# A decoder layer on one core: setup of the cross-attention moved into the steps of the last part of self-attention

### What does this kernel compute?

```python
x = x + attn(layernorm(x), wq, wk, wv, wo)             # 16 heads of 64, 512 positions each
x = x + xattn(layernorm(x), ctx, ctx, Wq, bq, ...)     # 16 heads of 8, 77 context positions
x = x + ffn(layernorm(x), ...)                         # 8 experts, 2 per token, and a shared one

def xattn(query, key, value, ...):
    Q, K, V = proj(query, Wq, bq), proj(key, Wk, bk), proj(value, Wv, bv)
    scores = einsum('bhqd,bhkd->bhqk', Q, K) / sqrt(8)
    thr = softplus(raw_thresholds)                     # one for each head
    scores = where(scores <= thr, -1e9, scores)
    out = einsum('bhqk,bhkd->bhqd', softmax(scores), V)
    return out.reshape(B, S, 128) @ Wo.T + bo
```

### What was edited?

The thresholds are made at the kernel's start, for all chunks at once (the host lays them out by chunk, and the 10 small products that spread them are gone). The keys of all batches, the expanded keys and the first batch's normalised tokens, queries, maxima and values are made in steps of the last part of self-attention: each engine has a list by step. The tensors for that lie where self-attention's tensors of the other parity, no longer read, lay; the projection banks of PSUM hold the products. The statistics of 12 of the 16 token tiles move to the part before (k = 20 on), those of two more to k = 3, their root comes at k = 6. The first half of the last output projection moves into k = 28. Of the loads, two groups and the spread context of the first two batches go out in the last part. The loops over the chunks are kept.

```diff
+                if part == PARTS - 1 and gl == 2:
+                    sp.wait_ge(ov_full, LAST)
+                    for name in EARLY_FIRST:
+                        sp.dma_start(t[name], t[f"{name}_in"]).then_inc(t["early_loaded"], 16)
+                if part == PARTS - 1 and gl == 3:
+                    for name in EARLY_REST:
+                        source = t["bo_in"].partition_broadcast(P) if name == "bo" else t[f"{name}_in"]
+                        sp.dma_start(t[name], source).then_inc(t["early_rest"], 16)
+                if part == PARTS - 1 and gl == 4:
+                    spread_context(sp, t, 0)
+                if part == PARTS - 1 and gl == 5:
+                    sp.dma_start(t["ctx_rep"][:, 1, :], t["head_row_in"]).then_inc(t["head_row_loaded"], 16)
+                if part == PARTS - 1 and gl == 7:
+                    sp.wait_ge(t["head_row_ready"], 1)
+                    spread_context(sp, t, 1)
...
+            def ahead_of_cross(k):
+                if k == 1:
+                    pool.wait_ge(ov_full, LAST)
+                    for s in range(2):
+                        pool.memset(t["vals_lo"][:, s, 0:HX, HD:D].bitcast(F32), 0.0)
+                        pool.memset(t["vals_lo"][:, s, HX:XC, 0:HD].bitcast(F32), 0.0).then_inc(t["zeros_ready"], 1)
+                elif k == 5:
+                    for n in range(2):
+                        pool.wait_ge(vals_written[n], PARTS * 16)
+                    pool.memset(t["neg_maxT"][:].bitcast(F32), 0.0).then_inc(t["rows_cleared"], 1)
+                elif k in (13, 15):
+                    pool.wait_ge(k_hi_ready, 1)
+                    expand_keys(pool, t, 0, (k - 13) // 2)
+                elif k in (17, 19):
+                    pool.wait_ge(k_split, 1)
+                    expand_keys(pool, t, 0, (k - 13) // 2)
+                elif k in (29, 30):
+                    expand_keys(pool, t, 1, k - 29)
+                elif k == 31:
+                    for i in range(len(V_CHUNKS)):
+                        values_low(pool, t, 0, i)
+                    expand_keys(pool, t, 1, 2)
+                    expand_keys(pool, t, 1, 3)
...
+            def ahead_of_cross(k):
+                if k == 6:
+                    root(act, t["work2"], root_wanted, root_ready, EARLY_TILES, 2)
+                elif k == 11:
+                    act.wait_ge(k_ready, 1)
+                    act.activation(t["k_hi"][:], t["k_all"][:], ACT.Copy).then_inc(k_hi_ready, 1)
+                elif k == 12:
+                    act.wait_ge(t["early_rest"], 16 * len(EARLY_REST))
+                    act.activation(t["xwq_hi"][:], t["xwqT"], ACT.Copy).then_inc(xw_hi_ready, 1)
+                elif k == 13:
+                    act.activation(t["ident_b"][:], ident[:], ACT.Copy)
+                    own_heads(0)
+                elif k == 14:
+                    act.wait_ge(xt_full, 1)
+                    act.activation(t["xnT2_hi"][:], pj[:, 1, :], ACT.Copy).then_inc(xt_hi_ready, 1)
+                elif k == 16:
+                    act.wait_ge(q_full, 1)
+                    act.activation(t["q2_hi"][:, 0, :], pj[:, 0, :], ACT.Identity, bias=t["xbias"][:, 0:1]).then_inc(t["q2_hi_ready"], 1)
+                elif k == 17:
+                    own_heads(1)
+                elif k == 20:
+                    act.wait_ge(t["head_row_loaded"], 16)
+                    act.activation(t["head_row_r"][:], t["ctx_rep"][:, 1, :], ACT.Copy).then_inc(t["head_row_ready"], 1)
+                elif k in (25, 26, 27):
+                    act.wait_ge(val_read, k - 24)
+                    values_high(act, t, 0, k - 25)
+            def own_heads(s):
+                act.activation(t["vals_hi"][:, s, 0:HX, HD:D], t["own_head"][:, 0:HX], ACT.Copy)
+                act.activation(t["vals_hi"][:, s, HX:XC, 0:HD], t["own_head"][:, HX:XC], ACT.Copy).then_inc(t["consts_ready"], 1)
...
+                elif k == 9:
+                    chain.wait()
+                    chain.link(dve.tensor_tensor(power, inverse, inverse, ALU.mult))
+                    dve.wait_ge(t["early_loaded"], 16 * len(EARLY_FIRST))
+                    dve.tensor_reduce(t["ctx_sum"][:], t["ctxT"], AX.X, ALU.add).then_inc(sum_ready, 1)
+                elif k == 10:
+                    chain.wait()
+                    chain.link(dve.tensor_tensor(power, power, var, ALU.mult))
+                elif k == 11:
+                    dve.wait_ge(first_full, 1)
+                    dve.tensor_scalar(t["k_all"][:].rearrange("p b k -> p (b k)"), pj[:, 0, 0:B * XK], t["xbias"][:, 1:2], None,
+                                      ALU.add).then_inc(k_ready, 1)
+                    dve.tensor_copy(t["v_sum"][:], pj[:, 0, B * XK:B * XK + B]).then_inc(k_ready, 1)
+                    chain.wait()
+                    chain.link(dve.tensor_scalar(power, power, -0.5, 1.5, ALU.mult, ALU.add))
+                elif k == 12:
+                    chain.wait()
+                    chain.link(dve.tensor_tensor(refined, inverse, power, ALU.mult))
+                elif k == 13:
+                    chain.wait()
+                    normalize_batch(dve, 0, x, t["moments2"], t["rstd2"], t["xn2"], t["xn2_ready"])
+                elif k == 14:
+                    dve.wait_ge(k_ready, 1)
+                    dve.wait_ge(k_hi_ready, 1)
+                    dve.tensor_tensor(t["k_lo"][:], t["k_all"][:], t["k_hi"][:].bitcast(F32), ALU.subtract).then_inc(k_split, 1)
+                    dve.wait_ge(xw_hi_ready, 1)
+                    dve.tensor_tensor(t["xwq_lo"][:], t["xwqT"], t["xwq_hi"][:].bitcast(F32), ALU.subtract).then_inc(xw_ready, 1)
+                elif k == 15:
+                    dve.wait_ge(xt_hi_ready, 1)
+                    dve.tensor_tensor(t["xnT2_lo"][:], pj[:, 1, :], t["xnT2_hi"][:].bitcast(F32),
+                                      ALU.subtract).then_inc(xt_ready, 1)
+                elif k == 17:
+                    dve.wait_ge(t["q2_hi_ready"], 1)
+                    dve.scalar_tensor_tensor(out=t["q2_lo"][:, 0, :], in0=pj[:, 0, :], scalar=t["xbias"][:, 0:1],
+                                             in1=t["q2_hi"][:, 0, :].bitcast(F32), op0=ALU.add, op1=ALU.subtract).then_inc(cut_read, 1)
+                elif k == 28:
+                    dve.wait_ge(row_full, 1)
+                    dve.wait_ge(t["rows_cleared"], 1)
+                    dve.tensor_copy(t["neg_maxT"][0:XH, 0, :], pj[0:XH, 0, :])
+                elif k == 29:
+                    normalize_batch(dve, 1, x, t["moments2"], t["rstd2"], t["xn2"], t["xn2_ready"])
+                for n in cuts_of(k - 1):
+                    i, heads = cuts[n]
+                    dve.wait_ge(cut_full, n + 1)
+                    dve.tensor_reduce(t["neg_max2"][:, i, heads.start:heads.stop],
+                                      pj[:, (n + 1) % 2, 0:len(heads) * XK].rearrange("p (h k) -> p h k", k=XK),
+                                      AX.X, ALU.max, negate=True).then_inc(cut_read, 1)
+                if k in (24, 25, 26):
+                    i = k - 24
+                    dve.wait_ge(val_full, i + 1)
+                    c = 0
+                    for r, js, _ in v_pieces(i):
+                        n = js.stop - js.start
+                        last = dve.tensor_tensor(t["vals2"][0:r, js], value_bank(i)[0:r, c * HD:(c + n) * HD]
+                                                 .rearrange("p (j d) -> p j d", d=HD), t["own_head"][0:r, js], ALU.mult)
+                        c += n
+                    last.then_inc(val_read, 1)
...
                     for n in range(PT // P):
-                        pe.wait_ge(attn_ready, target * HG + (n + 1) * (P // GT))
-                        for c in range(C // 2):
-                            last = pe.matmul(bank[:, n * D:(n + 1) * D], attn[:, c, n * P:(n + 1) * P], woT[:, c, :],
-                                             start=(c == 0), stop=(c == C // 2 - 1))
+                        last = output(bank, target, n)
                     last.then_inc(wo_full, 1)
                     return
                 last.then_inc(job_full, 1)
+            def output(bank, target, n):
+                pe.wait_ge(attn_ready, target * HG + (n + 1) * (P // GT))
+                for c in range(C // 2):
+                    last = pe.matmul(bank[:, n * D:(n + 1) * D], attn[:, c, n * P:(n + 1) * P], woT[:, c, :],
+                                     start=(c == 0), stop=(c == C // 2 - 1))
+                return last
+            def ahead_of_cross(k):
+                if k == 10:
+                    pe.wait_ge(t["early_loaded"], 16 * len(EARLY_FIRST))
+                    pe.wait_ge(v_ready, PARTS * (HG // 2))
+                    pe.wait_ge(sum_ready, 1)
+                    pe.matmul(pj[:, 0, 0:B * XK], t["xwkT"], t["ctxT"].rearrange("p b k -> p (b k)"), start=True, stop=True)
+                    pe.matmul(pj[:, 0, B * XK:B * XK + B], t["xwvT"], t["ctx_sum"][:], start=True, stop=True).then_inc(first_full, 1)
```

(146 more changed lines are left out.)

262 lines of the change are left out of this document (119 added, 143 removed).

### What does the profiler show before the change?

How to read it: one execution, slowest core, us unless ns; L and a number is a source line. 1 busy time by engine, 2 the same in 40 slices (tenths; PEclk the granted TensorE clock), 3 DMA queues, 4 the chain that set the end, 5 groups by cost and what they waited for, 6 DMA issues and landing times. The chain is left out here.

```text
span 842.3 us, 13146 instructions
## 1 busy us (share of the span) xinstructions
PE 769.8 (91%) x4460; PEld 573.6 (68%) x4468; DVE 600.8 (71%) x1388; ACT 441.2 (52%) x926; POOL 361.0 (43%) x295
## 2 busy tenths in 40 slices
PE   2599999999999999999999996798997879999998
PEld 2366676676776776766766555575664768888887
DVE  4779778698697797796885856678688655455554
ACT  3477556576576575675764544255556432222221
POOL 6055545555455455555454657258764130000000
PEclk9799999999999999999999995799998789999999
DMA  4331412402303214114023118100000000000000
GB/s 153 87 91 32 136 40 68 120 20 80 106 20 105 81 31 134 44 42 145 21 68 116 26 50 215 75 1 1 1 0 1 0 1 2 13 1 13 10 4 13
DMA packets 49714, 45.65 MB, mean 54 GB/s; under 512 B 14816, under 2 KB 46816, under 8 KB 49520
## 3 DMA queue, kind: packets, MB, share of 16 engines
q1 hardware_dynamic: 49648, 44.81, 18.8%
HBM read 18.58 MB, written 9.44 MB: 33 GB/s over the span
## 5 line engine op out<-in xcount | busy, mean ns | idle before, releaser
L347 POOL TENSOR_TENSOR p_sum<-p_sum,probs 128x512 f32<-128x512 f32 x128 | 163.8, 1280 | 178.3 <-ACT probs L391 175.2
L452 DVE TENSOR_REDUCE neg_max<-scores 128x1 fp32r<-128x512 f32 x256 | 170.6, 682 | 27.1 <-PE scores L610 26.0
L391 ACT ACTIVATE probs<-scoresT 128x512 f32<-128x512 f32 x256 | 147.7, 598 | 38.7 <-PE scoresT L652 34.9
L410 ACT ACTIVATE q_lo<-out_and_sum 1x128 fp32r<-1x128 f32 x256 | 68.4, 267 | 123.7 <-PE out_and_sum L617 121.5
L628 PE MATMUL out_and_sum<-probs,vals_self 128*64 128x256 f32 x1024 | 124.6, 385 | 0.0
L648 PE MATMUL scoresT<-qk 128*128 128x512 f32 x256 | 110.1, 430 | 0.1
L610 PE MATMUL scores<-qk 128*128 128x512 f32 x256 | 104.5, 409 | 4.2 <-DVE neg_max L452 3.8
L652 PE MATMUL scoresT<-q_lo,keys_ones 128*128 128x512 f32 x256 | 103.1, 403 | 5.2 <-ACT q_lo L410 5.2
L1336 DVE TENSOR_TENSOR hidden<-gate,u 128x512 f32<-128x512 f32 x72 | 49.4, 687 | 79.5 <-ACT gate L1311 79.5
L344 POOL TENSOR_TENSOR p_sum<-probs 128x512 f32<-128x512 f32 x64 | 81.9, 1280 | 56.3 <-ACT probs L391 54.5
L1311 ACT ACTIVATE gate<-g 128x512 f32<-128x512 f32 x72 | 42.9, 597 | 118.5 <-PE u L1427 118.5
(11 more groups left out here) (229 smaller groups left out, 1442.2 us busy)
## 6 DMA issues: line engine op xcount, KB each, us to landing
qk<-qk SPq DMA_DIRECT2D x128, 64.0 KB, 2.0
vals_across<-staged_vals SPq DMA_DIRECT2D x16, 512.0 KB, 3.0
keys_ones<-qk SPq DMA_DIRECT2D x128, 64.0 KB, 2.0
vals_self<-vals_across SPq DMA_DIRECT2D x64, 128.0 KB, 2.9
ctx_rep<-in_ctxT SPq DMA_DIRECT2D x4, 616.0 KB, 7.9
up<-in_up SPq DMA_DIRECT2D x2, 1024.0 KB, 6.7
x_res<-in_x SPq DMA_DIRECT2D x4, 256.0 KB, 3.7
down<-in_down SPq DMA_DIRECT2D x1, 1024.0 KB, 8.8
```

What stands on the lines that cost most here:

```text
L347: pool.tensor_tensor(total, total, probs[:, ml % PB, :], ALU.add)\
L391: act.activation(probs[:, ml % PB, :], st[:, ml % 2, :], ACT.Exp, scale=DH ** -0.5).then_inc(p_ready, 1)
L410: last = act.activation(row[:, b * P:(b + 1) * P], ov[GT * b:GT * b + 1, (gl + 1) % 2, 0:P], ACT.Copy)
L452: dve.tensor_reduce(neg_max[:, ml // KB % 4, ml % KB * GT:ml % KB * GT + 1], sc[:, ml % 2, :], AX.X, ALU.max, negate=True).then_inc(max_re ...
```

### What were the times without the change?

| what | before |
|---|---|
| median of 3 runs (lowest, highest) | 844.66 us (841.78 to 846.18) |
| the profiled execution: its time, its span | 844.13 us, 842.3 us |
| TensorE, VectorE, ScalarE, GpSimd busy | 91%, 71%, 52%, 43% of the span |
| cross-attention block starts (first transfers issued) | 506.97 us |
| its first chunk's product starts | 534.88 us |
| first product of the experts' block | 658.42 us |
| TensorE's granted clock, 510 to 535 us (1 is full speed) | 0.50 |

### What happened to the run time?

New time over old: 0.9869, so faster.

| what | before | after |
|---|---|---|
| median (lowest, highest) | 843.22 us of 4 (841.41, 846.18) | 831.44 us of 4 (831.05, 833.11) |
| ratio after / before, 95% interval | | 0.9869 (0.985 to 0.9887) |
| profiled execution: time, span | 844.13, 842.3 us | 833.11, 831.3 us |
| cross-attention block starts | 506.97 us | 522.98 us |
| its first chunk's product | 534.88 us | 523.28 us |

What follows compares the result with a forecast made beforehand. One serial chain, with TensorE at half clock, was taken to set the time before the first chunk's product; in the last part TensorE is full. Gain 28.2 - 10.3, about 18 us, giving 826.5 us, range 817 to 836.

Steps and rivals of the forecast that it cites:

- The removed head: Between self-attention's last addition and the first chunk's product: 28.2 us of serial chain leave the path.
- The added work: Last part of self-attention, where TensorE is full: the products moved in lengthen the steps by about 7.3 us.
- The waits across engines: Same steps: waits for root's tables, tokens, queries and maxima, estimated at 2 us; last steps hide about 1.
- GpSimd's tail: Behind GpSimd's last sum: key products and low values, up to 8.8 us, ending near 517 us.
- The start of the chunk loop and its clock should be as before: Cross-attention's chunk loop: its start and its clock were forecast unchanged; no size given.
- The rival of waits at nearly every step: Last part: engines wait 1.5 us at each of twenty steps, 30 us, about 849 us; slower by over 0.5%: 0.06.

### Why was the prediction right in direction and range, and too large in its gain?

**The removed head: right, and the main cause.** I forecast that 28.2 us between self-attention's last addition and the first chunk's product would leave the path. The first chunk's product followed the start of its block by 27.9 us before and by 0.3 after. This 27.6 us is the cause of the 11.8 us that the kernel gained (843.22 to 831.44 us): the steps of the last part, which took the work in, grew by 16.4 us and gave that much of it back.

**The added work: right as a sum.** I put TensorE's added products at 7.3 us: 3.3 for the trial products (which find the score maxima of the first batch), 2.0 for the values and 2 for the rest. In the trace they are about 7: 2.2 for the trial products (4,928 columns at 0.23 us for 512), 2.5 for the values, 0.7 for the queries, 0.7 for the keys, 0.8 for two sets of transposes. With each trial product issued twice the steps took 1.3 us more, a little over half the length of what was added.

**The waits across engines: the step that failed.** The prediction said "waits across engines (the root's two tables, tokens, queries, maxima) I estimate at 2, and the last steps, without scores, hide about 1". The steps grew by 16.4 us; without the 7 of work and the 1.9 of output projection that was only moved in, 7.5 us are waits and what follows from them, against 2 - 1 = 1 in the sum. The largest is one wait: in TensorE's list the transposes of the first batch's tokens stand ahead of the next scores (step 14), and it stands 3.4 us for VectorE's normalisation of these tokens. Its clock falls to 1.2 GHz meanwhile, and up to 487.7 us its work takes longer (16 weighted sums 3.40 us instead of 1.95). With 14 products filling the wait the clock stayed up and the steps 12 to 19 took 17.47 us instead of 19.94, though the median, 831.45 us, did not fall. With the normalisation in one operation, which leaves out the other token tiles' own statistics, the wait was 1.86 us, these steps took 17.44 us, and the time was 828.84 us. Executions of kernels with these steps unedited differed by 0.9 us there, so each 2.5 is good to about 1. The rest is 0.9 us of waiting for the context's sums and 1.4 us at the trial products. Together these are 8.2 us; 0.4 comes off, since TensorE's waits for ScalarE's low parts of the queries, there before too, fell from 1.5 to 1.1 us. That makes 7.8 against the 7.5 to be explained.

**Why that wait was long.** VectorE came late: its four normalising operations took 2.44 us, and the operation ahead of them, of 14 columns, took 0.97 us. In the kernel before, while GpSimd stood, such an operation took 0.17 us and eight normalisations took 2.14, so that four are 1.1:

```profile
504.00 0.17 DVE L98 TENSOR_TENSOR early<-early 128x14 f32<-128x14 f32 x1
504.21 2.14 DVE L111 TENSOR_SCALAR xn<-x_res,early 128x128 f32<-128x128 f32 x8
```

The lost 1.3 us go with GpSimd in the same trace: of the four equal operations the first, beside a key product of GpSimd, took 0.71 us, the second, beside a sum, 1.30, and the last two, with GpSimd standing, 0.33 each. Each slow one ended just behind GpSimd's: the one of 14 columns at 479.41 us (GpSimd's sum at 479.38), the first normalisation at 480.64 (480.55), the second at 481.86 (481.78). With GpSimd's key product moved away, in a single execution, the first took 0.33 us, the second, still beside the sum, 1.34, and the four 2.10. The Trainium skill, on the page "SBUF — State Buffer", section "Who interferes with whom", says that VectorE and GpSimd share a pair of ports under an exclusive lock, which a VectorE operation needs when it has two inputs in SBUF and GpSimd reads there, or when it runs in a mode that takes both ports (a scaling such as this one can), and that the one that issues first keeps the other out for its whole length. The ends within 0.1 us of each other agree with it. No run took the sum away.

**Moving the wait is no cure.** With the transposes two steps later that wait was gone, and the steps 12 to 15 took 6.88 us instead of 11.14. But the trial products, now two in a step, waited 3.4 us instead of 1.5, nearly all of it for VectorE, the clock fell there, the steps 20 to 23 took 11.94 us instead of 7.43, and the kernel took 832.3 us.

**GpSimd's tail: right in kind, smaller in size.** I forecast up to 8.8 us behind its last sum, ending near 517 us, and ending the block. It took 6.7 us (515.98 to 522.66) and did end the block, 1.3 us after VectorE. It ended late because it began late: GpSimd's last sum of probabilities ended 15.6 us later than before, where I had counted 8.3. About 1 us of that is that operation itself, 2.27 us instead of 1.27 beside VectorE's normalisation of the second batch; no run separated the two. With two of its products moved into the next block, the 1.3 us behind VectorE was gone (7.26 us from the last weighted sum to the first chunk's product instead of 8.57).

**"The start of the chunk loop and its clock should be as before": not so in the profiled execution.** It began at full clock instead of half, and the chunks, up to the router's first product, took 122.6 us instead of 124.4; the experts' layer from there on took 185.4 instead of 183.0. The same code in the other runs took 121.6 to 125.9 us for the chunks and 182.2 to 185.2 for the experts' layer, so neither difference is put down to the change.

**The rival of waits at nearly every step: not so.** It put 1.5 us at each of twenty steps, 30 us, and the time at about 849 us (with 30 in place of the 8.3 the sum gives about 848). TensorE's waits in these steps come to 6.8 us in the trace, 1.5 of them there before, and none of them is for a transfer.

**What was luck.** The time, 831.44 us, is 4.9 above the forecast of 826.5. The longer steps were mis-sized by 7 to 8 us (16.4, or 15.6 up to GpSimd's last sum, where I had 8.3), and the range, up to 836, was wide enough to hold it; the tail, forecast 2.1 us too long, hid part of the miss.

### What carries over to other kernels?

Work put into the gaps of an engine's list of instructions costs its length and its waits: price each new wait by what the engine that feeds it does at that very step and what runs beside that engine, and add what the clock loses behind the wait (2.5 us behind 3.4 us here). A head of nearly 28 us was worth taking in although more than half of it came back. What an engine does behind its last needed result belongs in the next block, if that has room.

### What did the runs show of the hardware that was not expected?

The granted clock did not follow the length of the last wait alone. In the kernel after it stayed at 1.00 over an idle stretch of 2.35 us between the blocks, and in the kernel with one normalising operation it fell with a wait of only 1.86 us, to 0.66 on average from 480 to 485 us. In the kernel after it fell within the 3.4 us wait at step 14; in the one with GpSimd's tail moved it stayed at 1.00 through a wait of 3.41 us and fell 0.9 us behind it, with TensorE at work again. In the kernel with the filled wait the block's start fell to the lower level, after the same kind of idle stretch (2.34 us). What decides between these was not isolated.

The times of the chunks go with it. In the four profiled executions that kept full clock over the block's start the chunks took 121.6 to 122.7 us. In the four that began it at the lower level, or fell to it within 2 us, they took 124.1 to 125.9. No run changed the clock there alone, so that it is the cause is not shown.
